# A gated recurrence's output products and state products, issued in two runs or alternately

## The chip, the core and the metric

One core of a Trainium2 chip runs the whole program; the other cores are idle. The metric is the device time of one execution in microseconds (us). TensorE is called PE below, its weight loads PEld, VectorE DVE, ScalarE ACT, GpSimd POOL and SyncE SP, as the profile names them.

## The reference, cut to what matters

A language-model layer: embedding, an attention block that is a gated recurrence, and a mixture of eight experts. Almost all of the time is spent in the recurrence. For every sequence and head a 128 x 128 state `S` is carried over the tokens:

```python
def step(S, inp):
    qt, kt, vt, bt, gt = inp
    S = S * jnp.exp(gt)[..., None, None]
    for i in range(nh):                                   # nh = 3
        ki, vi, bi = (kt[:, :, i], vt[:, :, i], bt[:, :, i])
        kS = jnp.einsum('bhd,bhde->bhe', ki, S)
        S = S + bi[..., None, None] * (ki[..., None] * (vi - kS)[:, :, None, :])
    o = jnp.einsum('bhd,bhde->bhe', qt, S)
    return (S, o)
...
o = o * jax.lax.rsqrt(jnp.mean(o * o, -1, keepdims=True) + 1e-05) * rms_weight
o = o * jax.nn.silu(gate)
```

There are 16 sequences of 256 tokens and 8 heads.

## The kernel before, in words

The recurrence is done by chunks of C = 32 tokens, R = 96 steps (three per token). One pass of the loop handles one head's chunk of all 16 sequences: 8 heads x 8 chunks = 64 passes. Each engine has its program written out by hand in `attention`, and semaphores order the engines among each other. Every engine runs `pairs` (L455): a loop of 32 rounds, each with two passes written out (u = 0 and u = 1), so an engine's program branches back after every second pass (L457).

The work on PE in one pass, in order:

- `grams` (L569): products of keys and queries for the next chunk, four groups of four sequences, each into one of the banks wa_, wb_, tb0, tb1. Group g may write once DVE has read that bank in the pass before (waits on "state", L602 and L607); the last group also waits for "rt" (L605), as its bank held the sum of squares.
- `stream(PRE)` (L608): projections of the chunk after next and transposes, one at a time with ACT, through two banks (L549).
- three levels of a triangular inverse (L611 to L644), 48-column products with masks on DVE between them.
- keys and queries with the state (L646 to L651), then the solved right-hand sides (L652 to L662).
- **outputs** (L665 to L671): four groups of four products of 32 columns into `o_ps`. Group g waits for "xo", ACT's copy of its right-hand side (L666). After the last group "o" is counted up.
- **state updates** (L672 to L677): four groups of four products of 128 columns into four banks `SUB`; after each group "su" is counted up.
- one wait for "oqs" (L678), then the mean of squares of the outputs, one product of 512 columns (L679).

Each product is in float32, and the trace has two PE records for it, so 32 records for the 16 products of a stage and two for L679.

The other engines around this place. ACT: four copies that give "xo" (L779 to L781), two activations (L782, L783), then a wait for "o" and the square of the outputs (L784, L785), three more activations, then a wait for L679 and the square root "rt" (L791). POOL: a wait for ACT's square, then an addition of `osq` and `qsq` that gives "oqs" (L1046 to L1048); it is the last instruction of its pass. DVE: four groups of four state additions, group g after "su" of group g (L987 to L994), the last of its pass. The next pass begins on DVE with L800, and on PE with `grams` at L573. SP issues the DMAs of the inverse's blocks and stores the gated outputs; it waits for none of "xo", "o", "su" and "oqs".

Of the kernel before, what the change touches and what calls it, by code (L numbers as in the profile page):

```python
# [390 lines left out]
def attention(nc, t, head, ident, o_dram, sem):  # L391

    with ExitStack() as ctx:
        def sb(name, shape, dt=F32):
# [43 lines left out]
        S = {n: sem("m_" + n) for n in (  # L438
            "item", "item_out", "kkp", "qs", "p2", "zn", "ytt", "ks", "x",
            "o", "su", "rms", "small", "up", "upq", "sdec", "p2m", "zadd", "r", "state", "halo", "conv", "rr",  # L440
            "t1", "sn", "y", "xo", "silu", "osq", "oqs", "rt", "gtri", "qm", "diag", "qsq",
            "og", "stored", "passed", "sp_passed", "gate", "ud", "ul", "lane", "lanes", "zd", "zc", "zl")}
# [7 lines left out]
        def lo_hi(ap3, lev, half):  # L450

            w = BASE << lev
            return ap3.rearrange("p b (m two w) -> p b m two w", two=2, w=w)[:, :, :, half, :]
# [89 lines left out]
        def _(pe):  # L543
# [43 lines left out]
            def body(it, u):  # L587
# [23 lines left out]
                for lev in range(LEVELS):  # L611
                    last = lev == LEVELS - 1
                    for g in range(2):
                        if lev > 0:
                            pe.wait_ge(S["zadd"], NL2 * it + 2 * lev + g - 1)
                        for j in range(8):
                            b = 8 * g + j
                            mm = pe.matmul(GW[g][0:R, j * R // 2:(j + 1) * R // 2], up[0:R, u, b, 0:R],  # L618
                                           lo_hi(zt, lev, 0)[:, b], start=True, stop=True)
                        mm.then_inc(S["p2"], 1)  # L620
                    stream(SLOTS[lev][0])
                    for g in range(2):
# [3 lines left out]
                        for j in range(8):  # L626
# [3 lines left out]
                            else:  # L630
                                lhs, rhs = yt[:, b, :], p2[:, b, 0:R // 2]
                            mm = pe.matmul(GW[g][0:R, j * R // 2:(j + 1) * R // 2], lhs, rhs,  # L632
                                           start=True, stop=True)
                        mm.then_inc(S["zn"], 1)
                    stream(SLOTS[lev][1])
                    if not last:
                        for g in range(2):
# [3 lines left out]
                            for j in range(8):  # L641
                                mm = pe.transpose(GT[g][0:R, j // 4, (j % 4) * P:(j % 4) * P + R],
                                                  zt[:, 8 * g + j, :], ident[0:R, 0:R])
                            mm.then_inc(S["ytt"], 1)  # L644
                pe.wait_ge(S["y"], NY * (it + 1))
                for g in range(4):  # L646
                    for j in range(4):
                        b = 4 * g + j
                        mm = pe.matmul(KSB[g][:, j * HD:(j + 1) * HD], kq[:, u, b, :],  # L649
                                       state[:, b, :], start=True, stop=True)  # L650
                    mm.then_inc(S["ks"], 1)  # L651
                for g in range(4):  # L652
# [5 lines left out]
                    for j in range(4):  # L658
                        b = 4 * g + j
                        mm = pe.matmul(XB[g][0:R, j * HD:(j + 1) * HD], yt[:, b, :], xs[0:R, b, :],  # L660
                                       start=True, stop=True)
                    mm.then_inc(S["x"], 1)  # L662
                pe.wait_ge(S["qs"], 4 * (it + 1))
                pe.wait_ge(S["upq"], it + 1)
                for g in range(4):  # L665
                    pe.wait_ge(S["xo"], 4 * it + g + 1)  # L666
                    for j in range(4):
                        b = 4 * g + j
                        mm = pe.matmul(o_ps[:, b * C:(b + 1) * C], xs[:, b, :], up[:, u, b, R:],  # L669
                                       start=True, stop=True)  # L670
                mm.then_inc(S["o"], 1)  # L671
                for g in range(4):  # L672
                    for j in range(4):
                        b = 4 * g + j
                        mm = pe.matmul(SUB[g][:, j * HD:(j + 1) * HD], kd[:, b, :], xs[0:R, b, :],
                                       start=True, stop=True)
                    mm.then_inc(S["su"], 1)  # L677
                pe.wait_ge(S["oqs"], it + 1)  # L678
                pe.matmul(rms_ps, t["one_d"][:, :], osq[:, :], start=True, stop=True).then_inc(S["rms"], 1)  # L679

            pairs(pe, body)

        @block.scalar
# [878 lines left out]
```

## Time and profile before

| | |
|---|---|
| time, median of 3 runs | 5143.55 us (5131.98 to 5154.44) |
| profiled execution, its own time | 5157.11 us |
| its span, first to last instruction | 5155.4 us |
| mean granted PE clock over the span | 0.892 of full speed |
| busy share of the span | PE 90%, PEld 73%, DVE 66%, ACT 49%, POOL 16% |

Rows of the trace give, for an engine, the start, the busy time, the line, the operation, the tiles as out<-in, and the shapes. A PE record's end is modelled, and records of one run overlap a little, so the pitch of a run is read from starts. The granted clock has two levels, 1.00 (2.4 GHz) and 0.50 (1.2 GHz); a stretch with both shows a value between.

### The profile page before, as it was taken

What the parts mean: (1) busy time and instruction counts of PE and PEld (TensorE: products, weight loads), DVE (VectorE), ACT (ScalarE), POOL (GpSimd) and SP (SyncE); (2) the same over time, 40 slices, a digit from 0 to 9 for tenths busy, and PEclk for the clock granted to TensorE, in tenths of its full rate; (3) what the DMA queues carried; (4) which work ended last, traced back from release to release, by engine and by line L of the source; (5) the groups of instructions that cost most, each with busy time, mean ns of one, the idle gap of its engine ahead of it and who ended that gap; (6) DMA issues with size and microseconds to landing.
All of it is one profiled execution on the core that took longest, in us unless ns stands there. A gap on an engine that the chain in (4) does not pass through costs nothing. (4 is left out here: it accounts for less than half of the span.)

```text
span 5155.4 us, 90127 instructions
## 1 busy us (share of the span) xinstructions
PE 4654.1 (90%) x31444; PEld 3765.5 (73%) x31444; DVE 3419.7 (66%) x7646; ACT 2537.3 (49%) x5151; POOL 835.7 (16%) x649
## 2 busy tenths in 40 slices
PE   2799999999999999999999999999999999987994
PEld 1577777777777777777777777777777777775773
DVE  5776777777777777777777777777677777743011
ACT  2555555555555555555555555555555555532220
POOL 3111111111111111111111111111111111112002
PEclk8888988989998899888888999888899888988997
DMA  3000100000001000010000000100010000144222
GB/s 126 8 12 12 19 14 13 12 17 14 13 13 19 13 13 11 12 19 11 13 12 19 14 13 13 18 14 11 11 20 14 12 12 11 20 128 135 89 83 78
DMA packets 543206, 142.42 MB, mean 28 GB/s; under 512 B 466672, under 2 KB 527600, under 8 KB 542160
## 3 DMA queue, kind: packets, MB, share of 16 engines
q1 hardware_dynamic: 531792, 116.47, 11.2%
q0 software_dynamic: 4608, 12.59, 0.7%
q8 instruction: 328, 5.37, 0.4%
q10 hardware_dynamic: 6272, 6.29, 0.3%
q14 instruction: 206, 1.69, 0.1%
HBM read 78.56 MB, written 56.32 MB: 26 GB/s over the span
## 5 line engine op out<-in xcount | busy, mean ns | idle before, releaser
L813 DVE SCALAR_TENSOR_TENSOR cv<-raw,cw,cv 128x512 f32<-128x512 f32 x1386 | 1132.8, 822 | 34.0 <-ACT cv L711 1.4
L560 PE MATMUL pj<-xnT,w_h 128*128 (+1 forms) x1848 | 923.9, 624 | 223.6 <-ACT cv L711 218.6
L710 ACT COPY raw<-pj 128x512 f32<-128x512 f32 x462 | 273.2, 591 | 914.1 <-PE pj L560 827.6
L560 PEld LDWEIGHTS pj<-xnT,w_h 128*128 128x128 f32 x1848 | 321.0, 193 | 507.7 <-ACT cv L711 273.4
L1009 POOL TENSOR_TENSOR edx<-edx,qmask 96x512 f32<-96x512 f32 x66 | 83.1, 1259 | 1602.0 <-ACT sdn L704 1602.0
L719 ACT ACTIVATE kd<-pj,sm 96x128 f32<-96x128 f32 x1024 | 287.7, 365 | 87.7 <-PE pj L564 87.7
L981 DVE SCALAR_TENSOR_TENSOR xs<-tb,sm,xs 96x128 f32<-96x128 f32 x512 | 137.9, 339 | 280.1 <-PE tb L649 280.1
L711 ACT ACTIVATE cv<-pj,cw 128x512 f32<-128x512 f32 x462 | 317.2, 687 | 0.0
L1016 POOL TENSOR_TENSOR og<-rt,gate 128x512 f32<-128x512 f32 x65 | 105.1, 1617 | 1274.1 <-DVE rt L822 1274.1
L618 PE MATMUL wb_<-zy,up 96*96 96x48 f32 x3072 | 292.4, 248 | 0.0
L723 ACT ACTIVATE xs<-pj,sm 96x128 f32<-96x128 f32 x1024 | 287.0, 366 | 0.0
L618 PE MATMUL wa_<-zy,up 96*96 96x48 f32 x3072 | 284.7, 246 | 0.0
L618 PEld LDWEIGHTS wa_<-zy,up 96*96 96x96 f32 x3072 | 277.8, 165 | 0.0
L618 PEld LDWEIGHTS wb_<-zy,up 96*96 96x96 f32 x3072 | 276.5, 165 | 0.0
L669 PE MATMUL ta<-up,xs 128*128 128x32 f32 x2048 | 244.0, 279 | 0.0
L669 PEld LDWEIGHTS ta<-up,xs 128*128 128x128 f32 x2048 | 243.0, 198 | 0.0
L560 PE MATMUL pj<-xnT,w_g 128*128 x256 | 236.6, 1079 | 5.6 <-ACT sdn L704 5.3
L564 PEld LDWEIGHTS pj<-ident,vq 128*96 128x96 f32 x1024 | 125.9, 131 | 150.3 <-issue 149.9
L820 DVE RECIPROCAL rt<-rt 128x512 f32<-128x512 f32 x65 | 217.2, 3342 | 0.5 <-ACT rt L791 0.5
L969 DVE TENSOR_TENSOR zy<-zy,wb_ 96x384 f32<-96x384 f32 x192 | 105.6, 550 | 167.4 <-PE wb_ L632 167.4
L957 DVE TENSOR_TENSOR p<-wa_,lmask 96x384 f32<-96x384 f32 x192 | 105.8, 551 | 161.4 <-PE wa_ L618 161.3
L649 PEld LDWEIGHTS tb<-state,kq 128*128 128x128 f32 x1024 | 165.0, 242 | 63.3 <-issue 63.3
(262 smaller groups left out, 9702.6 us busy)
## 6 DMA issues: line engine op xcount, KB each, us to landing
o_dram<-og SPq DMA_DIRECT2D x64, 256.0 KB, 3.5
o_in<-o_dram SPq DMA_DIRECT2D x64, 256.0 KB, 4.8
zd_dram<-zl SPq DMA_DIRECT2D x65, 144.0 KB, 2.2
zy<-zd_dram SPq DMA_DIRECT2D x520, 18.0 KB
ud_dram<-up SPq DMA_DIRECT2D x520, 9.0 KB
w1s<-in_L_ffn_w SPq DMA_DIRECT2D x8, 1024.0 KB, 6.4
w2s<-in_L_ffn_w SPq DMA_DIRECT2D x8, 1024.0 KB, 9.9
w_h<-in_w_heads SPq DMA_DIRECT2D x9, 896.0 KB, 5.0
```

Of the source, the lines that this page charges most:

```text
L560: mm = pe.matmul(bank, w, src, start=(h2 == 0), stop=(h2 == KD_ - 1))
L564: mm = pe.transpose(bank[0:R, j * HD:(j + 1) * HD], src[:, 4 * a + j, :], ident[:, :])
L618: mm = pe.matmul(GW[g][0:R, j * R // 2:(j + 1) * R // 2], up[0:R, u, b, 0:R], lo_hi(zt, lev, 0)[:, b], start=True, stop=True)
L649: mm = pe.matmul(KSB[g][:, j * HD:(j + 1) * HD], kq[:, u, b, :], state[:, b, :], start=True, stop=True)
L669: mm = pe.matmul(o_ps[:, b * C:(b + 1) * C], xs[:, b, :], up[:, u, b, R:], start=True, stop=True)
L710: act.copy(raw[:, tile, :, CS - 1:], bank)
L711: ins = act.mul(cv[:, tile, :, :], bank, cw[:, tile, CS - 1:CS])
L719: ins = act.mul(kd[:, b, :], bank[0:R, j * HD:(j + 1) * HD], sm[:, u, 3, b:b + 1])
L723: ins = act.mul(xs[0:R, b, :], bank[0:R, j * HD:(j + 1) * HD], sm[:, u, 4, b:b + 1])
L813: dve.scalar_tensor_tensor(out=cv[:, tile, :, :], in0=raw[:, tile, :, i:i + C], scalar=cw[:, tile, i:i + 1], in1=cv[:, tile, :, :], op0=AL ...
L820: dve.reciprocal(rt[:, :], rt[:, :]).then_inc(S["rr"], 1)
L981: ins = dve.scalar_tensor_tensor(out=xs[0:R, b, :], in0=KSB[g][0:R, j * HD:(j + 1) * HD], scalar=sm[:, u, 5, b:b + 1], in1=xs[0:R, b, :], ...
```

## The change

PE issues the same 32 products of the two stages in another order. Where all four output groups came ahead of all four update groups, the order is now outputs 0, outputs 1, updates 0, outputs 2, updates 1, outputs 3, updates 2, updates 3. Each output group keeps its wait for "xo", "o" is still counted up after output group 3, and "su" after each update group. Nothing changes on other engines.

```diff
-                for g in range(4):
+                def outputs(g):
                     pe.wait_ge(S["xo"], 4 * it + g + 1)
                     for j in range(4):
                         b = 4 * g + j
                         mm = pe.matmul(o_ps[:, b * C:(b + 1) * C], xs[:, b, :], up[:, u, b, R:],
                                        start=True, stop=True)
-                mm.then_inc(S["o"], 1)
-                for g in range(4):
+                    if g == 3:
+                        mm.then_inc(S["o"], 1)
+
+                def updates(g):
                     for j in range(4):
                         b = 4 * g + j
                         mm = pe.matmul(SUB[g][:, j * HD:(j + 1) * HD], kd[:, b, :], xs[0:R, b, :],
                                        start=True, stop=True)
                     mm.then_inc(S["su"], 1)
+
+                outputs(0)
+                outputs(1)
+                updates(0)
+                outputs(2)
+                updates(1)
+                outputs(3)
+                updates(2)
+                updates(3)
                 pe.wait_ge(S["oqs"], it + 1)
```

## Rows read from the trace of the kernel before

**Rows 1.** The page, part 1: busy time, share of the span, instructions.

```profile
PE 4654.1 (90%) x31444; PEld 3765.5 (73%) x31444; DVE 3419.7 (66%) x7646; ACT 2537.3 (49%) x5151; POOL 835.7 (16%) x649
```

**Rows 2.** Groups by line on PE: shape, count | busy us, mean ns | idle before.

```profile
L669 PE MATMUL ta<-up,xs 128*128 128x32 f32 x2048 | 244.0, 279 | 0.0
...
L675 PE MATMUL wa_<-xs,kd 96*128 96x128 f32 x512 | 122.5, 421 | 0.0
...
L675 PE MATMUL ta<-xs,kd 96*128 96x128 f32 x512 | 113.4, 391 | 0.0
L675 PE MATMUL wb_<-xs,kd 96*128 96x128 f32 x512 | 109.2, 386 | 0.0
L675 PE MATMUL tb<-xs,kd 96*128 96x128 f32 x512 | 81.2, 311 | 0.0
```

**Rows 3.** Timeline of PE, a pass after which the loop branches back.

```profile
2488.18 3.66 PE L669 MATMUL ta<-up,xs 128*128 128x32 f32 x32
2491.68 1.76 PE L675 MATMUL ta<-xs,kd 96*128 96x128 f32 x8
2493.23 1.92 PE L675 MATMUL wa_<-xs,kd 96*128 96x128 f32 x8
2494.94 1.29 PE L675 MATMUL wb_<-xs,kd 96*128 96x128 f32 x8
...
2496.96 1.02 PE L679 MATMUL tb<-osq,one_d 128*128 128x512 f32 x2
2498.70 1.11 PE L573 MATMUL wa_<-kq 128*96 128x128 f32 x8 [0.71 <-DVE state L991]
2499.64 1.04 PE L573 MATMUL wb_<-kq 128*96 128x128 f32 x8
2500.51 0.60 PE L573 MATMUL tb<-kq 128*96 128x128 f32 x4
2501.88 1.55 PE L573 MATMUL tb<-kq 128*96 128x128 f32 x12 [0.77 <-issue]
```

**Rows 4.** One line's instructions (L675): duration ns min/median/max, first and last start.

```profile
L675 PE MATMUL wa_<-xs,kd x512: 418/421/422, 252.3 to 4536.4; 96*128 96x128 f32 x171
```

**Rows 5.** Stretches: us, busy of PE, PEld, DVE, ACT, POOL, PEclk, DMA share, GB/s.

```profile
2528.70:2531.40 2.70, 2.70 (x36) 2.70 (x33) 0.55 (x1) 1.47 (x5) 0.00 (x0) 1.00 0.00 0
...
2756.50:2761.60 5.10, 5.10 (x49) 5.10 (x48) 5.03 (x17) 4.32 (x7) 0.00 (x0) 1.00 0.00 0
2761.70:2765.10 3.40, 3.40 (x34) 3.40 (x32) 2.71 (x4) 2.51 (x5) 1.38 (x1) 1.00 0.02 5
2765.20:2771.80 6.60, 6.60 (x32) 6.60 (x32) 3.27 (x12) 3.81 (x5) 2.27 (x2) 0.50 0.35 27
```

**Rows 6.** Timeline of ACT and POOL in the pass of rows 3.

```profile
2491.88 0.60 ACT L785 ACTIVATE osq<-ta 128x512 f32<-128x512 f32 x1 [1.16 <-PE ta L669]
2492.63 1.28 POOL L1048 TENSOR_TENSOR osq<-osq,qsq 128x512 f32<-128x512 f32 x1 [2.75 <-ACT osq L785]
...
2494.43 1.28 ACT L791 ACT_TABLE_LOAD   x1
...
2498.02 0.69 ACT L791 ACTIVATE rt<-tb,eps_rms 128x512 f32<-128x512 f32 x1 [2.31 <-PE tb L679]
```

**Rows 7.** The loop's own instructions (L457): ns min/median/max, first and last start.

```profile
L457 PEldq COMPARE_BRANCH  x31: 3343/3493/4022, 321.4 to 4399.3; - x31
...
L457 PEldq COMPARE_BRANCH  x1: 3356/3356/3356, 2495.1 to 2495.1; - x1
...
L457 ACTq COMPARE_BRANCH  x1: 45/45/45, 2498.1 to 2498.1; - x1
```

**Rows 8.** Timeline of PE, another pass after which the loop branches back.

```profile
2761.68 3.78 PE L669 MATMUL ta<-up,xs 128*128 128x32 f32 x32
...
2772.08 1.02 PE L679 MATMUL tb<-osq,one_d 128*128 128x512 f32 x2
...
2775.96 1.55 PE L573 MATMUL tb<-kq 128*96 128x128 f32 x12 [0.47 <-issue]
```

**Rows 9.** Stretches as in rows 5, at the beginning of a round of the loop.

```profile
2503.30:2508.00 4.70, 2.39 (x11) 1.12 (x9) 4.17 (x13) 2.61 (x5) 0.00 (x0) 1.00 0.01 2
2510.00:2512.00 2.00, 1.59 (x6) 0.79 (x5) 2.00 (x7) 1.41 (x4) 0.00 (x0) 0.50 0.00 0
```

## The prediction, made before the changed kernel had run

> **What bounds the kernel now.** First the page's busy shares: PE is busy 90% of the span, the next engine 66% [rows 1], so what shortens PE's work or its waits shortens the pass. Then PE's groups by line, for the two stages that the change touches [rows 2]: the output products (L669) and the four update groups (L675) have no idle time ahead of them anywhere. Nothing waits there; these stages last as long as PE takes. The reader is to see the mean durations, though: update records of the same shape take 421 ns in bank wa_ and 311 in tb.
>
> The timeline of one pass shows why [rows 3]. The output run is 32 records at (3.66 − 0.28) / 31 = 0.109 us, 0.87 for a group of eight. An update group starts 1.71 after the one ahead of it (2493.23 to 2494.94), while a key group of the same count and width (2499.64 to 2500.51) takes 0.87. So update groups run at half speed. In every one of the 64 passes group wa_ does: its shortest record takes 418 ns [rows 4]. The stretches tell the clock [rows 5]: 1.00 in the 128-column products ahead of the outputs, 1.00 during the run of 32-column outputs, 0.50 in the updates behind it. A fall behind the run of narrow products, in each pass, is what PE pays for the order of today.
>
> **The change, term by term.** Count from a pass's first output product (t = 0). No instruction, DMA or wait is added or removed; SP and its queue are passed by nothing. Output groups 2 and 3 come later by one and two update groups, update groups 0 and 1 earlier by two and one output groups.
>
> *(a) The clock.* The longest run of narrow products is cut from four groups to two, with wide ones behind and ahead. The trace has no such alternation. Nearest from below is the whole run of four, 3.5 us, which is followed by 0.50; nearest from above the 48-column products, 2.7 us at a clock that stayed 1.00 [rows 5]. Two groups are 1.7 us and narrower. I take it that the clock stays up, as the alternation is nearer to the stretch that holds (half of its products are 128 wide). Worth: the update groups are busy 426.3 us in all [rows 2], 256 groups at 1.04 would be 266; of 0.88 that a half-speed group is busy more (1.92 against 1.04) [rows 3], 0.84 is pitch, so 160 × 0.84 / 0.88 = 153. The outputs add 244.0 − 64 × 3.66 = 10. Together 163, or 2.5 us a pass. The other end is 0.
>
> *(b) The wait for the mean of squares (L678).* "o" now comes behind six groups: 6 × 0.87 + 0.18 for the last one's tail = 5.40. From the end of the outputs (2491.84) over ACT's square to the end of POOL's addition (2493.91) are 2.07 us [rows 3, 6], so "oqs" is there at 7.47. PE is through with eight groups at 6.96: a new wait of 0.5, and L679 starts at 7.6. Today it starts at 8.8 or 10.4 [rows 3, 8], long after "oqs" (5.7). So 0.55 of the 2.5 is given back; PE's pass shortens by 1.95. Behind that wait stand L679, the key products of the next pass and, after every second pass, the branch.
>
> *(c) The branch.* After every second pass PE's sequencer shows a branch of 3.4 to 4.0 us [rows 7]. In the pass shown it begins at 2495.1, t = 6.9 [rows 3, 7], under the second half of the updates: the sequencer is ahead of the half-speed array, and "oqs" had come at 5.7. It ends at 2498.4, the first key product follows at once, and a second gap ends at 2501.88, 3.4 after the branch. The product behind that gap is at t = 13.7 in this pass, one of 22 whose updates ran half of their time at the lower clock; in the nine others, with updates wholly at it, it is near 14.3 [rows 8]. If the branch waits for "oqs" like what is ahead of it, it begins at 7.47 plus the issue of four instructions, about 7.8, and the same product comes 6.8 later, at 14.6. So a pass with a branch doesn't shorten by 1.95; it gets longer by about 0.9. Evidence that it waits: ACT idled 2.31 us ahead of its last instruction, which started at 2498.02 when L679 was done, and its branch is at 2498.1, not earlier [rows 6, 7]. Ends for this term: 0.3 (against the nine later passes) and 1.2 (should the four instructions take twice the 0.3).
>
> *(d) A longer idle time of PE.* With the branch at 7.8 and 3.4 long, PE stands from the end of L679 (8.6) to 11.6, 3 us where it is 0.7 today [rows 3]. In the nearest rows a stretch in which PE was half idle is followed by a clock of 0.50 [rows 9]. At half speed four key groups would take up to 4 × 0.84 = 3.4 more, of which the second gap and a rise of the clock in between cover half or more. Ends 0 and 1.7; I take 0.5, as the work just ahead and behind is dense. The Trainium skill, "TensorE: Matmul & The Clock Gate", section "Why this matters for your kernels", advises against idle gaps between bursts, since the clock drops after them. By that rule every such pass would pay the upper end, and the sum below would end at about +21 us.
>
> *Costed at nothing.* ACT's square comes 1.7 later; the three activations and the table load behind it (3.3 us) then end at about 9.4, and the root "rt" at 10.1. It is wanted by the last key group, at 11 where no branch stands between; 0.9 of cover is left. If that were gone, PE would wait by as much. DVE's state groups come earlier, except the last, which follows update group 3 as today, so DVE starts its next pass no later.
>
> *Sum.* 32 passes without a branch: 32 × −1.95 = −62. 32 with one: 32 × (0.9 + 0.5) = +45. Together −17 us: the profiled execution's 5157.1 would be 5140. It ran 13.6 above the median of the runs shown, so against the median: 5143.55 − 17 = 5126.
>
> **The rivals.**
>
> *The branch doesn't wait (R1).* The sequencer hands the waiting product over and goes on to the branch, at t = 6.9 or so as today. The products behind the second gap then come as today (13.7 to 14.3), so passes with a branch neither gain nor lose, and the others keep 1.95: −62, 5081. Against it speaks ACT's branch [rows 6, 7]. The Trainium skill says this for PE: "Perfetto Trace Analysis", section "Tensor Engine Instruction (MATMUL, LD_WEIGHTS)", has an instruction with a wait pushed into a wait queue and the sequencer free for the next. By ACT's row this trace doesn't agree, though that is another engine.
>
> *The clock falls all the same (R2, slower).* Place: somewhere in the alternated groups, for about as long as it falls today in the shorter pass [rows 3]. Price: 1.7 us, so L679 starts at 8.7, 0.9 before today's mean of 9.6 (6.96 + 0.1 + 2.5): 32 × −0.9 = −29. But "oqs" is late as well, by up to 0.9, and the branch starts near 8.7, 1.8 later than now: +58. With half of the passes paying (d) the sum is +29 to +45, near 5180. It decides from the point where the branch is delayed by more than the other pass gains, here 0.9. For it: group wa_ has never run at full speed [rows 4].
>
> *Everything gains (R3).* Both kinds of pass shorten by 1.95, −125, 5019. It needs a branch 2 us ahead of today's; I see nothing that would start it.
>
> The order in the instruction stream is the order on PE, so the change does do what it says.
>
> **How the numbers follow.** A change of 0.5% (26 us) is about what a measurement of this kernel can tell from none. My forecast, (a) to (d), has 0.50. With its terms' ends (−62, +10 to +38, 0 to +54) its own range is 5092 to 5174: faster 0.10, same 0.36, slower 0.04. R1 has 0.23, faster. R2 has 0.20: 0.16 slower, 0.04 same. R3 has 0.05, faster. What is left, 0.02, I count as same. Together faster 0.38, same 0.42, slower 0.20. The range runs from below R1 to just short of R2, 5060 to 5176, and leaves out R3 and half of R2.
>
> **What would show it.** (a): records of L675 in wa_ fall to about 275 ns, and the clock of that stretch reads 1.00. (b): L679 has some 0.5 us of idle ahead of it, released by POOL's addition. (c): PE's branch begins after that addition has ended, and the first key product behind it comes about 11.6 after the first output product, not 10.5. (d): 0.50 in the key products after a branch. I am wrong in (a) if wa_ still shows 421; in (c) if the branch begins ahead of the addition's end; and if passes without a branch don't shorten by about 2 us, something else bounds them: ACT's "rt" first, DVE's state groups second.

## The result, and the profile after

The changed kernel takes 5170.17 us (median of 8 runs, 5168.84 to 5174.25) where the kernel before takes 5148.99 (8 runs, 5126.07 to 5160.76): ratio 1.0048, interval 1.0031 to 1.0066. That is slower by half a per cent; the forecast was 5126, 17 us less than the median of the first three runs. All lines behind the changed place have a number 11 higher now, the mean of squares is L690, the outputs still L669, the updates L677.

Page of after, part 1, the line that answers to [rows 1]:

```profile
PE 4588.4 (89%) x31444; PEld 3675.2 (71%) x31444; DVE 3429.4 (66%) x7646; ACT 2542.4 (49%) x5151; POOL 835.9 (16%) x649
```

PE is busy 66 us less, and yet the span is 12 us longer (5167.2 against 5155.4). So PE's work got faster, and more than that went into idle time. Where the work got faster, one line's instructions and then the groups by line of PE show (the first answers to [rows 4], the next to [rows 2]); the last line is the key products' in the trace of before:

```profile
L677 PE MATMUL wa_<-xs,kd x512: 275/275/356, 248.9 to 4546.5; 96*128 96x128 f32 x171
```

```profile
L677 PE MATMUL wa_<-xs,kd 96*128 96x128 f32 x512 | 72.8, 285 | 0.0
L690 PE MATMUL tb<-osq,one_d 128*128 128x512 f32 x128 | 72.0, 645 | 16.8 <-POOL osq L1059 16.8
L573 PE MATMUL wa_<-kq 128*96 128x128 f32 x520 | 97.9, 350 | 102.6 <-issue 83.7 <-ACT kq L746 18.8
```

```profile
L573 PE MATMUL wa_<-kq 128*96 128x128 f32 x520 | 71.3, 281 | 35.2 <-ACT kq L735 18.8 <-DVE state L991 15.6 <-issue 0.7
```

Update records in wa_ fall from 421 ns to 275 in the median. The key records in wa_ rise from 281 ns to 350 in the mean over all passes, and the idle time ahead of them from 35.2 us to 102.6, most of it put down to "issue". One pass with a branch, timeline of PE, answers to [rows 3]:

```profile
2494.03 1.87 PE L669 MATMUL ta<-up,xs 128*128 128x32 f32 x16
2495.74 1.14 PE L677 MATMUL ta<-xs,kd 96*128 96x128 f32 x8
2496.71 0.98 PE L669 MATMUL ta<-up,xs 128*128 128x32 f32 x8
2497.53 1.14 PE L677 MATMUL wa_<-xs,kd 96*128 96x128 f32 x8
...
2501.61 1.12 PE L690 MATMUL tb<-osq,one_d 128*128 128x512 f32 x2 [0.26 <-POOL osq L1059]
2505.30 2.02 PE L573 MATMUL wa_<-kq 128*96 128x128 f32 x8 [2.57 <-issue]
2507.11 1.65 PE L573 MATMUL wb_<-kq 128*96 128x128 f32 x8
2508.59 1.91 PE L573 MATMUL tb<-kq 128*96 128x128 f32 x16
...
2514.97 3.62 PE L560 MATMUL pj<-xnT,w_h 128*128 x4 [2.31 <-ACT cv L722]
```

POOL in the same pass, and then the loop's own instruction (L457) in that pass and over all rounds ([rows 6], [rows 7]):

```profile
2500.27 1.28 POOL L1059 TENSOR_TENSOR osq<-osq,qsq 128x512 f32<-128x512 f32 x1 [4.54 <-ACT osq L796]
```

```profile
L457 PEldq COMPARE_BRANCH  x1: 3316/3316/3316, 2501.7 to 2501.7; - x1
...
L457 PEldq COMPARE_BRANCH  x31: 3277/3396/3743, 318.1 to 4413.2; - x31
```

POOL's addition ends at 2500.27 + 1.28 = 2501.55, the mean of squares starts at 2501.61, the branch at 2501.7: 7.7 after the first output product, where it was 6.9. It is about as long as before (median 3396 ns; 3493 in [rows 7]). Behind it the key products come in pitches of 1.8 and 1.5 a group instead of 0.9. Stretches of that pass, columns as in [rows 5], the last one from a pass without a branch:

```profile
2494.00:2501.40 7.40, 7.34 (x66) 7.15 (x64) 5.93 (x16) 4.46 (x8) 2.51 (x2) 1.00 0.29 22
...
2502.80:2505.20 2.40, 0.00 (x0) 0.00 (x0) 0.68 (x2) 1.25 (x2) 0.00 (x0) 0.94 0.01 3
2505.40:2508.60 3.20, 3.20 (x17) 3.20 (x18) 0.94 (x3) 0.00 (x0) 0.00 (x0) 0.54 0.02 5
2508.70:2511.00 2.30, 2.30 (x19) 2.02 (x18) 2.17 (x4) 0.00 (x0) 0.00 (x0) 1.00 0.00 0
...
2575.20:2578.60 3.40, 3.40 (x33) 3.40 (x32) 3.13 (x8) 1.45 (x2) 0.00 (x0) 1.00 0.00 0
```

The alternated groups run at 1.00 from end to end. The key products run at 0.54 behind the idle stretch, 17 records in 3.2 us, and at 1.00 where no branch stands ahead, 33 in 3.4. Means over 31 passes of each kind, from the starts of PE's records and the clock's stretches (us; a pass runs from its first output product to the next pass's; "levels" is the first product of the triangular inverse, L618; "half" is time at the lower clock):

```
                       outputs      half     levels to       half     whole
                       to levels    in it    next outputs    in it    pass
before, no branch        26.24      5.51       40.36         8.81     66.59
before, branch           29.52      6.39       39.87         7.82     69.39
after,  no branch        24.14      0.00       40.57         9.25     64.71
after,  branch           31.73      6.61       40.07         7.93     71.79
```

A pass without a branch became 1.88 shorter, one with it 2.40 longer; over 31 rounds that is 31 x 0.52 = +16, and what lies around these rounds is 4 us shorter.

### The profile page after: what moved, and what is told of

The parts are those of the page before. It is cut to its first block and busy times, and to the rows that moved or that the text cites. A ratio compares the mean times of both kernels' runs of the same rounds, so it can differ in the third digit from the quotient of the medians.

```text
span 5167.2 us, 90127 instructions
## 1 busy us (share of the span) xinstructions
PE 4588.4 (89%) x31444; PEld 3675.2 (71%) x31444; DVE 3429.4 (66%) x7646; ACT 2542.4 (49%) x5151; POOL 835.9 (16%) x649
## 5 line engine op out<-in xcount | busy, mean ns | idle before, releaser
L560 PE MATMUL pj<-xnT,w_h 128*128 (+1 forms) x1848 | 947.6, 638 | 229.5 <-ACT cv L722 224.4
L618 PE MATMUL wb_<-zy,up 96*96 96x48 f32 x3072 | 292.4, 248 | 0.0
L618 PE MATMUL wa_<-zy,up 96*96 96x48 f32 x3072 | 284.7, 245 | 0.0
L618 PEld LDWEIGHTS wa_<-zy,up 96*96 96x96 f32 x3072 | 277.8, 165 | 0.0
L618 PEld LDWEIGHTS wb_<-zy,up 96*96 96x96 f32 x3072 | 276.5, 165 | 0.0
L669 PE MATMUL ta<-up,xs 128*128 128x32 f32 x2048 | 244.7, 268 | 0.0
L669 PEld LDWEIGHTS ta<-up,xs 128*128 128x128 f32 x2048 | 244.0, 192 | 0.0
L649 PEld LDWEIGHTS tb<-state,kq 128*128 128x128 f32 x1024 | 181.4, 264 | 66.0 <-issue 66.0
```

Of the source, the lines that this page charges most:

```text
L560: mm = pe.matmul(bank, w, src, start=(h2 == 0), stop=(h2 == KD_ - 1))
```

## The experiments

Each ratio is against runs of the kernel before on the same chip, with its 95% interval. All kernels compute the whole result.

**Which passes gain.** The new order in half of the passes: in those without a branch (e1, u == 0) or in those with one (e2, u == 1).

```diff
+                alternate = u == 0        # e2: u == 1
+                order = ("o0 o1 u0 o2 u1 o3 u2 u3" if alternate else "o0 o1 o2 o3 u0 u1 u2 u3").split()
+                for step in order:
+                    (outputs if step[0] == "o" else updates)(int(step[1]))
```

> The new order only in the passes behind which the loop does not branch; the others keep the run of four output groups. Theory (the branch waits for the addition that the mean of squares needs, and PE's longer idle time behind it brings the lower clock): these passes keep their gain of about 1.9 us and nothing is lost at the branch, 32 x -1.9 = -60, ratio to before 0.988. Rival A (the later outputs delay square, root and the next pass everywhere): half of the loss of the change, ratio 1.002. Rival B (the total is set by where the clock falls in other stages, whichever pass is changed): ratio 0.995 to 1.003.

Measured: 5092.36 us, 0.9911 (0.9887 to 0.9935). Its passes in the new order take 65.29 us, 1.30 less than in before and not 1.88: in 7 of the 32 the clock still falls between the first output product and the mean of squares.

> The new order only in the passes behind which the loop branches. Theory: all of the loss and none of the gain, 32 x +2.4 = +78, ratio 1.015; branch at 7.7 us after the first output product, first key product at 11.4. Rival A: half of the loss of the change, ratio 1.002. Rival B: 0.997 to 1.005.

Measured: 5217.46 us, 1.0159 (1.0133 to 1.0185). The halves have opposite signs: the whole loss sits in the passes with a branch.

**The branch alone.** The order of before, but in passes with a branch PE waits for its own last update group ahead of the branch, so that the branch comes late while outputs and updates stand as they were.

```diff
                 pe.wait_ge(S["oqs"], it + 1)
...
+                if u == 1:
+                    pe.wait_ge(S["su"], 4 * it + 3)
+                    pe.sem_inc(S["pe_passed"], 1)
```

> The order of before, but PE waits for its own third update group before it branches. Theory: the branch starts at 8.0 to 8.9 us instead of 6.9, so its round begins 1.3 later and part of the half-speed key products comes on top: 32 x (+1.3 to +2.0) = +42 to +64, ratio 1.008 to 1.013, with no product moved. Rival A and B, in which the branch plays no part: ratio 0.999 to 1.002.

Measured: 5203.12 us, 1.0125 (1.0095 to 1.0155). Its branch starts 8.37 after the first output product in the mean, instead of 6.86, and its pass is 71.86 instead of 69.39. The timeline shows the idle time of after, with the old order ahead of it; the branch of this pass starts at 2524.3:

```profile
2516.01 3.66 PE L669 MATMUL ta<-up,xs 128*128 128x32 f32 x32
...
2524.78 1.02 PE L679 MATMUL tb<-osq,one_d 128*128 128x512 f32 x2
2528.08 1.11 PE L573 MATMUL wa_<-kq 128*96 128x128 f32 x8 [2.27 <-issue]
```

A late branch alone, later than in after, costs as much as a pass with a branch lost there. Here the first key group runs at full speed (1.11), so not all of that is the clock of the key products.

**How late "oqs" is.** Two and two (e3: o0 o1 u0 o2 o3 u1 u2 u3), "oqs" earlier; one by one (e4: o0 u0 o1 u1 o2 u2 o3 u3), "oqs" later.

```diff
+                for step in "o0 o1 u0 o2 o3 u1 u2 u3".split():     # e4: "o0 u0 o1 u1 o2 u2 o3 u3"
+                    (outputs if step[0] == "o" else updates)(int(step[1]))
```

> The changed kernel with output group 3 directly behind group 2, so the outputs are done one update group earlier. Theory (branch behind the addition): the addition ends at 6.6 us, before PE is through, so its product starts 0.5 earlier and the branch at about 7.1 instead of 7.7; if the clock stays up, 64 x -0.5 and something at the branch, ratio to before 0.995 to 1.000. Rival B (the length of two passes is held near 136.5 us by falls of the clock elsewhere, as in the two kernels with the new order in all passes): ratio 1.004 to 1.007 again, the 0.5 coming back as half clock in another stage.

Measured: 5167.21 us, 1.0051 (1.0034 to 1.0068), not the gain that the theory gave but what rival B gave. "oqs" is there at 6.6 to 7.5, but the clock falls again in 37 of the 64 passes, between the first output product and the mean of squares; update records in wa_, groups by line of e3:

```profile
L677 PE MATMUL wa_<-xs,kd 96*128 96x128 f32 x512 | 106.7, 374 | 0.0
```

> Outputs and updates strictly in turn, so the last output group is seventh instead of sixth: 0.87 us later. Theory: the addition ends 0.87 later, at 8.4, the product behind it starts 0.87 later in all 64 passes and the branch in 32, so +56 on the changed kernel, 5226, ratio to before 1.015; clock 1.00 in the stretch. Rival A says the same of the sign but by less, as root and next pass have 0.9 us of cover: 1.005 to 1.008. Rival B: no fixed sign, 1.000 to 1.010.

Measured: 5170.96 us, 1.0069 (1.0046 to 1.0092). A miss. The wait did grow, as the group of the mean of squares in e4 shows against 16.8 us of idle in after:

```profile
L690 PE MATMUL tb<-osq,one_d 128*128 128x512 f32 x128 | 72.0, 645 | 73.8 <-POOL osq L1059 73.8
```

But from the levels to the next outputs e4 takes 39.37 and 39.34 with 6.83 us of half clock in it, where after takes 40.57 and 40.07 with 9.25 and 7.93. What the wait added ahead of the levels (0.9 to 1.1 a pass) came back behind them (0.7 to 1.2). The three new orders (e3, after, e4) differ by up to 1.8 us in the time of "oqs", and their intervals of the ratio overlap.

**Filling the idle time.** In passes with a branch, two products of 512 columns that nothing reads, ahead of the branch.

```diff
+                if u == 1:
+                    pe.wait_ge(S["item_out"], base + NS)
+                    for _ in range(2):
+                        pe.matmul(pj[:, k_parity[0] % 2, :], t["one_d"][:, :], osq[:, :], start=True, stop=True)
```

> The changed kernel with two more products of 512 columns behind the mean of squares in the passes that branch; their result is never read. They cost PE 1.7 us of its idle time and the branch 0.4 (eight more instructions). Theory: the key products behind the branch run at 273 ns again instead of 421, which is worth more than the 0.4; loop passes 0.5 to 1.0 shorter, ratio to before 0.998 to 1.003. Rival: half clock there costs nothing, as the second gap hides it: 0.4 x 32 = +13 on the changed kernel, ratio 1.007. Rival B: unchanged, 1.004 to 1.007.

Measured: 5164.49 us, 1.0053 (1.0027 to 1.008), no clear difference to after: the gain that was expected didn't show. The key products have no half clock any more (3.20 us a pass in after, 0.00 here), and the levels come 0.67 sooner in these passes (31.06). Yet the pass is only 0.32 shorter (71.47), and the next one 0.80 longer (65.51), with 2.42 us of half clock ahead of its levels where after had none. The fall was moved, not removed; the price of the fall in the key products can't be read from this run.

**Fewer branches.** Four passes written out in the loop, with the new order (e6) and the old (e7).

```diff
-            with eng.Fori(0, IT // 2) as i:
-                for u in range(2):
-                    body(i * 2 + u, u)
+            with eng.Fori(0, IT // 4) as i:
+                for u in range(4):
+                    body(i * 4 + u, u % 2)
```

> The changed kernel with four passes written out in the loop instead of two, on all engines: 16 branches instead of 32. A pass with a branch took 71.8 us and one without 64.7. Theory: 16 x -7.1 = -114 on the changed kernel, near 5056, ratio to before 0.984. Rival A (root, additions and the next pass are late everywhere): nothing but the branch itself, 16 x -2.9 = -46, ratio 0.996. Rival B: the falls of the clock take it back, 0.995 to 1.004.

Measured: 5085.05 us, 0.9899 (0.9858 to 0.9939), a smaller gain than the theory's.

> The kernel before with four passes written out in the loop. A pass with a branch took 69.4 us and one without 66.6. Theory: 16 x -2.9 = -46, ratio to before 0.991, so that the new order with four passes is ahead of the old with four by 0.7%, where with two passes it is behind by 0.5%. Rival A and B: the new order stays behind the old one by about 0.5%.

Measured: 5053.15 us, 0.9835 (0.9798 to 0.9873). A miss, and the one that counted: with half of the branches gone the old order should have been the slower one. Take the second and third of each four passes. In the old order they spend 9.64 us from the first output product to the next key products, in the new 8.73. Behind that, from the first product of the levels to the products with the state, the old order takes 31.47 and the new 33.18, of which 4.84 and 8.84 are at the lower clock. One of the levels' groups, by line, in e7 and then in e6:

```profile
L632 PE MATMUL wb_<-zy,p 96*96 96x48 f32 x1024 | 141.6, 310 | 0.0
```

```profile
L632 PE MATMUL wb_<-zy,p 96*96 96x48 f32 x1024 | 166.7, 346 | 0.0
```

So what the outputs and updates gain, another stage gives back: its falls of the clock move. All passes without a branch taken together, the new order is only 0.12 us shorter (65.08 against 65.20). The passes with a branch turn the sign: 72.38 against 68.77, and in 11 of these 16 the clock falls under the new order's outputs and updates too.

**The fall in the levels.** In after the levels run at the lower clock behind the decay product (L552), which contracts over 32 rows and starts at 2476.34 in the round shown. Two stretches of after, the decay product with the 48-column products behind it, and then the stretch with the gate's projection (w_g):

```profile
2476.00:2482.00 6.00, 6.00 (x38) 5.43 (x37) 4.53 (x17) 4.36 (x5) 0.99 (x1) 0.64 0.01 4
2482.00:2487.00 5.00, 5.00 (x14) 2.93 (x14) 0.55 (x1) 0.90 (x2) 1.59 (x2) 0.50 0.09 30
```

The edit lets the two decay products (L552, L554) contract over 128 rows, of which 96 are zeros; the result is the same. It is tried on both orders, with two passes in the loop (e10, e11) and with four (e13, e12).

```diff
-            t["suf3"] = sb("suf3", [C, P])
+            t["suf3"] = sb("suf3", [P, P])      # rows C to P are zeros
-        gtri = sb("gtri", [C, B, C])
+        gtri = sb("gtri", [P, B, C])            # rows C to P are zeros
-                    mm = pe.matmul(bank[:, 0:B], t["ones"][0:C, :], gtri[:, :, C - 1], start=True, stop=True)
+                    mm = pe.matmul(bank[:, 0:B], t["ones"][:, :], gtri[:, :, C - 1], start=True, stop=True)
```

> The kernel before, with the two decay products (32 rows) over 128 rows, of which 96 are zeros: same result, same columns, same number of instructions. In all kernels so far the clock falls behind these products, in the triangular levels, and stays at 0.50 for some 8 us of each pass up to the products with the state. New theory (what the order gives is taken back by where that fall comes and how long it lasts): without it 3 to 4 us a pass go, near 4920, ratio 0.95 to 0.965. Rival (rows don't matter to the clock, the fall is due to the narrow products of the levels): 0.998 to 1.002.

Measured: 5040.05 us, 0.9802 (0.9765 to 0.9838), less than expected. From the levels to the next outputs a pass has 3.08 and 2.20 us at the lower clock (without and with a branch) instead of 8.81 and 7.82, and is 2.20 and 2.04 shorter there, not 3 to 4. Ahead of the levels it has more, 6.72 and 7.16 instead of 5.51 and 6.39, and gives back 0.58 and 0.25.

> The changed kernel with the same 128 rows. New theory: 3 to 4 us a pass go here too; as the branch still costs, it stays within 1% of the kernel before with 128 rows: ratio 0.95 to 0.965. Rival: 1.003 to 1.007.

Measured: 5030.63 us, 0.9783 (0.9761 to 0.9806), again less than expected, and no clear lead over e10: in 27 of its 64 passes the clock falls under the outputs and updates, where after has no such pass.

> The changed kernel with four passes in the loop and 128 rows. With two levers out of the way (half of the branches, the fall in the levels) the new order should show its own gain: passes without a branch 1.1 to 1.9 us shorter than those of the old order with four passes and 128 rows, those with a branch 2 to 3 longer: 48 x -1.5 + 16 x 2.5 = -32, ratio to before 0.93 to 0.95 and 0.3 to 1.0% ahead of the old order with the same two edits. Rival (the clock's falls take back whatever is saved): old and new order within 0.2% or the new one behind, as with 32 rows.

Measured: 4899.93 us, 0.9537 (0.9516 to 0.9559), just outside the expected ratio.

> The kernel before with four passes in the loop and 128 rows. New theory: ratio to before 0.935 to 0.955, 0.3 to 1.0% behind the new order with the same two edits. Rival: ahead of it by 0.6%, as with 32 rows.

Measured: 4949.32 us, 0.9639 (0.9618 to 0.966), slower than expected; the lead of the new order is at the upper end of what was expected. Groups by line, e12 and then e13 (lines 1 higher than in e6, and 1 higher than in e7):

```profile
L633 PE MATMUL wb_<-zy,p 96*96 96x48 f32 x1024 | 97.5, 248 | 0.0
L678 PE MATMUL wa_<-xs,kd 96*128 96x128 f32 x512 | 86.1, 321 | 0.0
L561 PE MATMUL pj<-xnT,w_g 128*128 x256 | 158.2, 751 | 45.9 <-ACT sdn L716 25.1 <-ACT edx L711 20.9
```

```profile
L633 PE MATMUL wb_<-zy,p 96*96 96x48 f32 x1024 | 97.5, 248 | 0.0
L676 PE MATMUL wa_<-xs,kd 96*128 96x128 f32 x512 | 121.5, 418 | 0.0
L561 PE MATMUL pj<-xnT,w_g 128*128 x256 | 179.7, 842 | 45.9 <-ACT sdn L705 25.1 <-ACT edx L700 20.9
```

The levels' product takes 248 ns under either order, where it took 310 to 346: the fall there is gone. With both edits the new order is ahead, by 1.0% with four passes in the loop (4899.93 against 4949.32), where without this edit it was behind by 0.6% (5085.05 against 5053.15). Not all of the gain stayed: the gate's projection (w_g) and, under the new order, some updates (321 ns) still meet falls.

**The best of both.** The new order in the three passes without a branch and the old in the one with it (e14), and eight passes in the loop with the new order (e15) and the old (e16), all with 128 rows.

```diff
+                passes[0] += 1
+                alternate = passes[0] % 4 != 0       # e14
...
+            with eng.Fori(0, IT // 8) as i:          # e15, e16
+                for u in range(8):
+                    body(i * 8 + u, u % 2)
```

> Four passes in the loop, 128 rows, the new order in the three passes without a branch and the old order in the one with it. With both edits, a pass with a branch took 68.6 us in the new order and 67.3 in the old. Theory (the branch is the new order's only loss once the levels hold the clock): 16 x -1.3 = -21 on the new order in all four, near 4880, ratio to before 0.949 to 0.952. Rival (the clock takes it back): 0.953 to 0.957.

Measured: 4897.64 us, 0.9535 (0.9501 to 0.957), the same as e12 and what the rival gave. So in that kernel the order of the one pass with a branch no longer costs what e2 showed: that pass is 0.66 us shorter in the old order (67.91 against 68.57).

> The new order, eight passes in the loop, 128 rows: eight branches instead of sixteen. A pass with a branch is 6.1 us longer than one without (68.6 against 62.5). Theory: 8 x -6.1 = -49 on four passes, near 4851, ratio 0.943 to 0.946. Rival (the clock takes it back): 0.950 to 0.954.

Measured: 4838.09 us, 0.942 (0.939 to 0.9449), the best version: 5.8% under the kernel before.

> The old order, eight passes in the loop, 128 rows. A pass with a branch is 3.4 us longer than one without (67.3 against 63.9). Theory: 8 x -3.4 = -27 on four passes, near 4922, ratio 0.957 to 0.960, so the new order leads by 1.4%, up from 1.0% with four passes. Rival: a lead of 1.0% or less.

Measured: 4905.99 us, 0.9543 (0.9515 to 0.957). The new order leads by 1.4%, as expected.

## Why the prediction was wrong

**(a) The clock: right for this kernel, with some luck.** With two narrow groups between wide ones the trace of after has no lower clock between the first output product and the mean of squares in any of the 64 passes, where before has 5.0 us a pass, and some in all 64. R2, the fall all the same, didn't come. The same order with other surroundings does meet it, among others in 7 of 32 passes of e1, 13 of 64 of e5, 14 of e6, 27 of e11 and 16 of e12. So the alternation makes the fall rarer and doesn't exclude it; and as the passes of after follow each other almost alike (see Open), its 64 passes are not 64 separate trials.

**(b) The wait for "oqs": right.** It was put at 7.47 and came at 7.52; L690 was put at 7.6 and starts at 7.57. A pass without a branch shortened by 1.88, forecast 1.95. ACT's "rt" and DVE's state groups, costed at nothing, show no wait that took this gain.

**(c) The branch: right.** It waits: it starts 7.68 after the first output product in the mean (forecast 7.8), 0.81 later than before (forecast 0.9). R1 and R3 fall: with L690 waiting until 2501.55, the branch came at 2501.7, and in e4, where "oqs" comes at 8.41 in the mean, at 8.56. R1 goes with what the Trainium skill states in "Perfetto Trace Analysis", section "Tensor Engine Instruction (MATMUL, LD_WEIGHTS)": an instruction with a wait is pushed into a queue and the sequencer goes on. For PE's branch this trace doesn't agree; the wait itself has no record in it, so in what form it was issued stays open.

**(d) The clock behind the idle time: the step that failed**, in its size. It was taken at 0.5 ("as the work just ahead and behind is dense") with ends 0 and 1.7, and priced the key products alone; it measures 1.40, the growth from the branch's start to the levels (24.05 against 22.65). It has two halves. The key stage at half clock (3.20 us a pass, none before) makes them take 5.15 instead of 4.39 up to the first projection, while they start 0.18 sooner behind the branch: 0.58, about what I took (the second gap, 18.2 us in all before and 0.6 in after, covers the rest, as forecast). The other 0.82 is in the projections behind (15.18 against 14.36), of which the sum had nothing: there PE idles 2.31 us for ACT in both kernels, and behind it 2.97 us are at the lower clock instead of 1.98. Where the clock holds, the projections take as long in both (13.73 in 13 of 31 passes of before, 13.74 in 4 of 31 of after); where it falls they take 14.82 in before and 15.39 in after. So the fall behind that idle time came in 27 of 31 passes instead of 18, and cost more. The timeline above has that group at 3.62; in before's pass, groups of four of the same line:

```profile
2507.90 2.66 PE L560 MATMUL pj<-xnT,w_h 128*128 x4 [2.31 <-ACT cv L711]
```

With the measured sizes the terms are 32 x -1.88 and 32 x (0.81 + 1.40 + 0.2 behind the levels), +17 us instead of -17; the medians differ by 21, the two profiled executions by 12. The run e9, where the key products keep their clock and the projections have 2.97 too, shows the second half by itself: from branch to levels 23.30, 0.65 over before. The Trainium skill, "TensorE: Matmul & The Clock Gate", section "Why this matters for your kernels", advises against idle gaps between bursts, since the clock drops after them; with the upper end of (d) paid in every such pass, that gave +21. The trace agrees in that the 2.57 us of idle are followed by 0.54. That the sum agrees is luck: the 1.7 was to be paid in the key products, which took 0.76 more, and 0.82 of the 1.40 lies behind another idle time, which was there before.

**What the sum left out.** It took each stage's gain as kept. In after that is small, 0.2 us a pass behind the levels. The runs e4, e5 and e7 show more: where the clock falls elsewhere changes with the edit, and gives back a loss (e4) or takes a gain (e5, e6 against e7). With the levels' fall removed and four or eight passes in the loop the new order leads by 1.0% to 1.4%; with two passes (e11 against e10) its lead is not clear of noise.

**Open.** In after, 24 of 31 pairs of passes are 136.4 to 136.6 us long, in e4 29 of 31 are 136.4 to 136.8, where before's range from 133.0 to 139.5; what holds them there wasn't settled. Why the same order meets the fall in some kernels and not in others wasn't settled either, nor why the edit to 128 rows left more lower clock under the outputs and updates.

## What to carry to other kernels

Before adding a wait ahead of a loop's end, look where the engine's own branch starts: if it had been hidden under queued work, a late release costs the delay and the idle time behind it. Ahead of a change that speeds up one stage where the clock falls, list all stages in which it falls; then remove the worst of them too, or measure whether the gain moves there. Price the fall behind every idle time on the way to the next stage, and not only behind the one that the change adds. After each such edit compare the orders again: the sign of this one turned with four passes in the loop and the 128 rows together, and not with four passes alone.

## What the hardware showed that was not expected

- A wait of PE's sequencer holds its branch: 7.68 against 7.52 for the release in the mean, and a wait added by hand (e9) moved the branch from 6.86 to 8.37.
- A product over 32 rows and the same one padded with zeros to 128 rows differ in what follows: 310 to 346 ns against 248 for the levels' products in wb_ (e7 and e6 against e13 and e12), and 2.0% (e10 against before) to 3.7% of the time (0.9537 in e12 over 0.9899 in e6).
- Idle time ahead of L690 rose from 16.8 to 73.8 us (e4) without a longer execution.
